# A four-layer graph network on one core: how the sums over the rows of nodes without edges are formed

## The edit

The sums are formed another way: over the nodes that have no edge (STATU, from the rows of the dense stage), plus the u of each node's last edge (STATE, as before). TU, UG, the gather of old u rows by GpSimd, the sums of the dense stage and of the old rows, and the steps of layer 2's chain that turned, masked and summed the old rows are gone. Between layer 0 and layer 1 a table of 0/1 columns (UM, stored as UMD) is built from MAP: 1 where a node has no edge. In layer 2 each pair also loads two blocks of 1000 node rows from T3 with their 0/1 columns; PE multiplies rows by columns in eight matmuls of two columns, ScalarE squares the rows in place, PE does eight more, and ScalarE copies the four resulting columns to STATU. These steps are counted by semaphores of their own, not by the lane's chain. The step lengths and lane offsets of the dense stage and of layer 2 in PACE are others.

```diff
@@ -56,16 +56,16 @@
-    "d1": ((0, 37, 241, 278),
...
+    "d1": ((0, 34, 281, 315),
...
-    "l2": ((0, 182, 273, 364),
...
+    "l2": ((0, 112, 227, 339),
...
@@ -110,10 +110,9 @@
-        UG = nc.dram_tensor("UG", (NQ, TE, 512), F32).ap()
...
-        TU = nc.dram_tensor("TU", (N, D), F32).ap()
...
+        UMD = nc.dram_tensor("UMD", (TE, NQ, 4 * J), F32).ap()
@@ -159,14 +158,16 @@
-        STATD = sb("STATD", [128, 2, NB])
...
-        STATF = sb("STATF", [128, 2, NQ])
+        STATU = sb("STATU", [128, 4, NQ])
+        UM = sb("UM", [TE, NQ, 4 * J])
+        UMQ = lanes("UMQ", 4 * J)
...
+        USUMS = MC[1][:, 128:130]
@@ -180,8 +181,8 @@
-        URING = [sb(f"URING{k}", [TE, 512]) for k in range(2)]
-        DTILE = [b[:, 512:1024] for b in BIG1]
+        UROWS = [(BIG1[l][:, 512:1024], BIG2[l][:, 0:512]) for l in range(L)]
+        MAPTILE = [b[0:MP, 0:W].bitcast(I32) for b in RW]
@@ -196,7 +197,7 @@
-        u_in, u_out = ([sem(f"{n}{l}") for l in range(2)] for n in ("u_in", "u_out"))
+        urows_in, urow_steps = ([sem(f"{n}{l}") for l in range(L)] for n in ("urows_in", "urow_steps"))
@@ -264,14 +265,14 @@
                    *elu_steps[1:], *ln_names(3), "res3", *ln_names(4), "outT2", "xr", "rows2", "xrb",
-                   *gate_steps, "u", "outT3", "us", "rows3", "uq")
+                   *gate_steps, "u", "outT3", "rows3")
         P1 = Phase("l1", *edges, "tT", "cat", "own", "hold0", "hold1", "logit", "lg", "leaky", "mc0", "mx0", "mc1",
...
                    *elu_steps[:-1], *ln_names(3), "res3", *ln_names(4), *out_steps)
-        P2 = Phase("l2", *edges, "tT", "cat", "own", "dT", "dm", "ds", "hold0", "dq", "hold1", "q", "qb", "kv", "qk", "vc", "logit", "lg",
+        P2 = Phase("l2", *edges, "tT", "cat", "own", "hold0", "hold1", "q", "qb", "kv", "qk", "vc", "logit", "lg",
                    "mc0", "mx0", "mc1", "mx1", "dr", "drn", "dw", "exp", "den0", "den1", "b", "wv", "s0", "s1",
@@ -280,7 +281,7 @@
-        for P_, n_ in ((P0, 2), (P1, 4), (P2, 2), (PD, 16), (P4, 4)):
+        for P_, n_ in ((P0, 2), (P1, 4), (P2, 2), (PD, 12), (P4, 4)):
             P_.stores, P_.credit = n_, n_
@@ -321,6 +322,7 @@
         HALF = (slice(0, 64), slice(64, 128))
+        UROW_STEPS, UROWS_DONE = 5, 4
@@ -485,11 +487,10 @@
                     store_rows_of(PD, l, node_rows(T2, b)[:, half], row_tile(ROWS[l], 2 * D)[:, half, :, D:2 * D])
-                    store_rows_of(PD, l, rows_in_order(TU, node_at(b, half)), row_tile(ROWS[l], 2 * D)[:, half, :, 0:D])
                     store(PD, l, XN[:, bass.ds(node_at(b, half), W)], H[l][hs, :])
...
-            run(PD, loadsD, "res1", ("rows1", stores1), ("uq", stores3))
+            run(PD, loadsD, "res1", ("rows1", stores1), ("rows3", stores3))
@@ -506,7 +507,13 @@
+            for k in range(4):
+                sp.wait_ge(map_moved[k], 16 * (NT // 4))
+            for k, b in enumerate(MAPTILE):
+                sp.dma_start(b, map_v[:, k * W:(k + 1) * W]).then_inc(pdma, 16)
             wait_phase_done(sp, P0)
+            sp.wait_ge(starts, 5)
+            sp.dma_start(UMD[:, :, :], UM[:, :, :]).then_inc(pdma, 16)
             first_credit(P1)
@@ -537,15 +544,26 @@
-            for k in range(2):
-                sp.wait_ge(u_out[k], 16 * (NQ // 2))
-
...
                 q = pair(i, l)
-                load_rows(P2, l, DTILE[l][0:TE, :], UG[q, :, :])
                 loads12(P2, i, l, q, own_x2, SAME, FIRST, NEGP)
-                for half, hs in enumerate(HALF):
-                    load(P2, l, S[l][2][hs, :], mask_of(LAST, 64, q, half))
+
+            def u_rows(i, l):
+
+                sp.wait_ge(urow_steps[l], (i * UROW_STEPS) + UROWS_DONE)
+                sp.nop(nofuse=True)
+                q = pair(i, l)
+                sp.dma_start(UMQ[l][0:TE, :], UMD[:, bass.ds(q, 1), :].rearrange("p n c -> p (n c)")).then_inc(urows_in[l], 16)
+                for k, o in enumerate(UROWS[l]):
+                    rows = node_rows(T3, q * 2 + k)
+                    for ps in PARTS:
+                        for half in range(2):
+                            sp.dma_start(o[ps].rearrange("p (h j c) -> p h j c", h=2, j=J)[:, half],
+                                         rows[ps, half, :, 0:D]).then_inc(urows_in[l], 16)
+
+            def more_u(i, l):
+                if not isinstance(i, int) or i + 1 < P2.n(l):
+                    u_rows(i + 1, l)
@@ -565,7 +583,11 @@
                 sp.sem_inc(turned_out[l], 16 * 4)
-            run(P2, loads2, "drn", ("u", turned2), ("um", more2), ("rowsu", lambda i, l: store_rows(P2, T3, i, l, 2 * D)))
+            sp.wait_ge(pdma, 16 * 21)
+            for l in range(L):
+                sp.sem_inc(urow_steps[l], UROWS_DONE)
+                u_rows(0, l)
+            run(P2, loads2, "drn", ("den0", more_u), ("u", turned2), ("um", more2), ("rowsu", lambda i, l: store_rows(P2, T3, i, l, 2 * D)))
@@ -742,22 +764,6 @@
-            def u_gather(n_):
-
-                if n_ >= 2:
-                    g.wait_ge(u_out[n_ % 2], 16 * (n_ // 2))
-                for h in range(2):
-                    for j in range(J):
-                        c = (2 * j + h) * D
-                        rows_to(u_in[n_ % 2], URING[n_ % 2][:, c:c + D], TU, DSTC, (NQ - 1 - n_) * J2 + h * J + j)
-                if n_:
-                    u_store(n_ - 1)
-
-            def u_store(n_):
-
-                g.wait_ge(u_in[n_ % 2], 16 * J2 * (n_ // 2 + 1))
-                g.dma_start(UG[NQ - 1 - n_, :, :], URING[n_ % 2][:, :]).then_inc(u_out[n_ % 2], 16)
-
@@ -769,8 +775,6 @@
                 gather(P1, l, TILE, D, T1, LASTC, NQ - 1 - n_)
-                u_gather(n_)
-            u_store(NQ - 1)
@@ -972,6 +976,15 @@
+            t.wait_ge(starts, 4)
+            for l in range(L):
+                t.wait_ge(P0.s[l], P0.end(l))
+            for k in range(2 * J):
+                last = t.transpose(PA[k // J][0:TE, k % J * MP:(k % J + 1) * MP],
+                                   MX[k // 2][0:MP, k % 2 * TE:(k % 2 + 1) * TE], IDN[0:MP, 0:MP])
+            last.then_inc(ptr, 1)
+            t.wait_ge(starts, 5)
+
@@ -1003,10 +1016,23 @@
+            def u_sums(P, i, l, place, bank_free, step, col):
+
+                if (yield P.place(place)):
+                    if not step:
+                        t.wait_ge(urows_in[l], i * (16 * 9) + 16 * 9)
+                    t.wait_ge(urow_steps[l], (i * UROW_STEPS) + (UROWS_DONE + step))
+                    after(P, i, l, bank_free, True)
+                    for c in range(2 * J):
+                        k, h, j = c // J, c // 2 % 2, c % 2 * 2
+                        m = (2 * h + k) * J + j
+                        last = mm(PB[l][:, W + col:W + col + 2], UROWS[l][k][0:TE, c % J * 128:(c % J + 1) * 128],
+                                  UMQ[l][0:TE, m:m + 2], c == 0, c == 2 * J - 1)
+                    last.then_inc(urow_steps[l], 1)
+
...
                 P = P2
-                yield from both_tiles(P, i, l, 16, 2 * J)
-                yield from pe(P, i, l, "own", lambda l: turn(PA[l], lambda j: DTILE[l][0:TE, j * 128:(j + 1) * 128]))
+                yield from both_tiles(P, i, l, 12, 2 * J)
                 yield from pe(P, i, l, "hold1", lambda l: mm(PA[l][:, 0:W], w_q, XD[l][:, :]))
@@ -1014,8 +1040,11 @@
                 yield from pe(P, i, l, "vc", lambda l: mm(PA[l][0:40, 0:W], HSEL[:, :], H[l][:, :]))
+                yield from u_sums(P, i, l, "mc0", "qk", 0, 0)
+                yield from u_sums(P, i, l, "dr", "qk", 3, 2)
                 def weights(l):
+                    t.wait_ge(urow_steps[l], (i * UROW_STEPS) + (UROWS_DONE + 5))
                     mm(PA[l][:, 0:W], B8[0:40, :], RW[l][0:40, W:2 * W])
@@ -1127,8 +1156,6 @@
                 yield from gate(P, i, l)
-                yield from sum_of(P, i, l, STATD, 0, MB, "u")
-                yield from sum_of(P, i, l, STATD, 1, MB, "us")
@@ -1166,12 +1193,17 @@
                 yield from each(P, i, l, "tT", on(XS), on(PA), ACT.Copy)
-                yield from sum_of(P, i, l, STATF, 0, Y, "dm")
-                yield from sum_of(P, i, l, STATF, 1, Y, "hold0")
                 yield from each(P, i, l, "q", on(Y), on(PA), ACT.Identity, bias=v["bq"])
...
                 yield from each(P, i, l, "logit", on(SQ, 40), on(PA, 40), ACT.Copy, scale=float(H2) ** -0.5)
+                if (yield P.place("mx0")):
+                    a.wait_ge(urow_steps[l], (i * UROW_STEPS) + (UROWS_DONE + 1))
+                    for o in UROWS[l]:
+                        a.activation(o[0:TE, :], o[0:TE, :], ACT.Square).then_inc(urow_steps[l], 1)
                 yield from each(P, i, l, "dw", lambda l: RW[l][0:40, :], lambda l: RW[l][0:40, :], ACT.Exp)
+                if (yield P.place("exp")):
+                    a.wait_ge(urow_steps[l], (i * UROW_STEPS) + (UROWS_DONE + 4))
+                    a.activation(STATU[:, :, bass.ds(pair(i, l), 1)], PB[l][:, W:W + 4], ACT.Copy).then_inc(urow_steps[l], 1)
```

(31 more changed lines are left out.)

## The program it belongs to

```python
def _L2_gnn_ref(x, edge_index, edge_attr, ...):
    q = (x @ Wq + bq).reshape(n, H, DH)
    ...
    out = jax.ops.segment_sum(alpha[:, :, None] * ve, dst, num_segments=n)
    out = out.reshape(n, d)
    x_r = x @ Wskip + bskip
    g = jax.nn.sigmoid(jnp.concatenate([out, x_r, out - x_r], axis=-1) @ Wbeta)
    out = g * x_r + (1.0 - g) * out
    mean = out.mean(axis=0)
    var = out.var(axis=0)
    out = (out - mean) * jax.lax.rsqrt(var + 1e-05) * gamma + beta_bn
    return jnp.where(out >= 0, out, 0.01 * out)
...
x = _layernorm(x + _L0_gnn_ref(...))
x = _layernorm(x + _L1_gnn_ref(...))
x = _layernorm(x + _L2_gnn_ref(...))
x = _layernorm(x + _L3_gnn_ref(...))
```

## Where the time went without the edit

| | |
|---|---|
| median of 3 runs | 6903.13 us (6897.47 to 6904.32) |
| the profiled execution | 6902.53 us, span 6900.6 us, mean granted clock 0.846 |
| busy share of the span | PE 83%, DVE 75%, ACT 52%, POOL 70% |
| DMA | 780.86 MB, 983017 packets, mean 113 GB/s |
| chain that ended last, by engine | PE 35%, DVE 25%, issue 15%, SPq 14%, ACT 7%, DMA 2% |

### One profiled run, no edit

How to read it: one execution, slowest core, us unless ns; L and a number is a source line. 1 busy time by engine, 2 the same in 40 slices (tenths; PEclk the granted TensorE clock), 3 DMA queues, 4 the chain that set the end, 5 groups by cost and what they waited for, 6 DMA issues and landing times.

```text
span 6900.6 us, 82809 instructions
## 1 busy us (share of the span) xinstructions
PE 5759.2 (83%) x14069; PEld 2356.0 (34%) x14069; DVE 5190.2 (75%) x7922; ACT 3583.4 (52%) x6256; POOL 4810.6 (70%) x3791
## 2 busy tenths in 40 slices
PE   4898998878967888888888887777777698878887
PEld 2444444434432222222222222333333244433333
DVE  3666666656758999999999995788888744458886
ACT  2888888875641222222222222344444387768886
POOL 4888888888878888888888810654444188877777
PEclk9999999989986677777777776777777799989999
DMA  2777777786542222222222211554544389975553
GB/s 62 188 185 187 184 189 187 186 145 118 118 92 44 50 47 49 49 49 48 49 50 48 49 26 25 135 131 131 136 127 129 87 212 215 217 171 113 111 120 71
DMA packets 983017, 780.86 MB, mean 113 GB/s; under 512 B 683389, under 2 KB 882567, under 8 KB 982844
## 3 DMA queue, kind: packets, MB, share of 16 engines
q1 hardware_dynamic: 791644, 611.76, 37.0%
q0 software_dynamic: 191200, 167.53, 12.5%
HBM read 417.82 MB, written 360.80 MB: 113 GB/s over the span
## 4 chain that ended last, share of the span: by engine, by line
PE 35%; DVE 25%; issue 15%; SPq 14%; ACT 7%; DMA 2%; DVEq 1%; POOL 1%; ACTq 0%; POOLq 0%
PE PA L841 21%; PE PB L841 12%; SPq L465 8%; DVE BIG L1338 5%; ACT SQ L1079 4%; DVE XD L1338 4%; SPq L450 3%; SPq L453 2%; DVE MX L1338 2%; DVE WD L1364 1%; DVE Y L1364 1%; DVE H L1364 1%; PE PA L926 1%; DMA UN<-MB 1%; DVE Y L1338 1%
## 5 line engine op out<-in xcount | busy, mean ns | idle before, releaser
L686 POOL DMA_INDIRECT TILE<-T,MAPV x800 | 1095.0, 1369 | 921.7 <-issue 527.4
L1079 ACT ACTIVATE SQ<-SQ 128x500 f32<-128x500 f32 (+2 forms) x1800 | 1091.8, 616 | 108.4 <-DVE SQ L1407 68.1
L1079 ACT ACTIVATE SQ<-PA,VEC 128x500 f32<-128x500 f32 x950 | 638.3, 672 | 705.5 <-PE PA L841 589.3
L841 PE MATMUL PA<-SQ,AVG 128*128 128x500 f32 x1200 | 693.1, 667 | 50.3 <-ACT SQ L1079 48.0
L702 POOL DMA_INDIRECT BIG<-T,MAPV x400 | 496.4, 1241 | 265.5 <-issue 265.5
L807 POOL DMA_INDIRECT out<-ROWS,SCATI x400 | 530.8, 1327 | 207.7 <-issue 119.7
L702 POOL DMA_INDIRECT BIG<-x,DSTI x400 | 506.3, 1266 | 188.3 <-issue 121.3
L702 POOL DMA_INDIRECT URING<-TU,DSTI x400 | 539.1, 1348 | 121.9 <-issue 119.2
L702 POOL DMA_INDIRECT MAPV<-MAP,SRCI x400 | 525.8, 1314 | 123.6 <-issue 121.3
L702 POOL DMA_INDIRECT BIG<-x,SRCI x400 | 506.0, 1265 | 121.9 <-issue 121.9
L733 POOL DMA_INDIRECT MAP<-MAPV,SCATI x400 | 504.2, 1261 | 122.0 <-issue 119.2
(11 more groups left out here) (279 smaller groups left out, 12012.4 us busy)
## 6 DMA issues: line engine op xcount, KB each, us to landing
T<-ROWS SPq DMA_DIRECT2D x150, 448.0 KB
MA<-MASKS SPq DMA_DIRECT2D x400, 125.0 KB
T<-ROWS SPq DMA_DIRECT2D x300, 112.0 KB
XD<-xT SPq DMA_DIRECT2D x200, 125.0 KB
XG<-BIG POOLq DMA_DIRECT2D x50, 500.0 KB
XN<-H SPq DMA_DIRECT2D x200, 125.0 KB
UN<-MB SPq DMA_DIRECT2D x200, 125.0 KB
MB<-MASKS SPq DMA_DIRECT2D x200, 125.0 KB
```

What stands on the lines that cost most here:

```text
L686: g.indirect_dma_start(tile[l][0:TE, c:c + cols], None, table, bass.IndirectOffsetOnAxis(index(q * J2 + h * J + j), 0)).then_inc(P.got[l], 16)
L841: return t.matmul(o, a, b, start=start, stop=stop)
L1079: a.activation(o(l), in_(l), f, **kw).then_inc(P.s[l], 1)
```

## Timing with the edit

Change in run time: +1.4%.

The changed kernel is slower: 6995.51 us median (6987.63 to 7004.78), a ratio of 1.0137 to the kernel before with a 95% interval of 1.0114 to 1.016, so 94 us more. The profiled execution has a span of 7003.0 us, 102.4 us more than the one of before.

The account below looks back on a forecast made before the run. Bounds: PE in the dense stage, POOL's gathers before layer 1 fills, DVE and PE together in layer 2. Terms -55 - 15 + 0 + 10 = -60 us gave 6845 us, between 6780 and 6915.

Parts of the forecast that it names:

- I set the two against each other: 0: Layer 2: DVE's saving, at most 34 us, and PE's 16 added matmuls less four transposes were taken to cancel: 0.
- About 10 us: Start of layer 2: loading the u rows of four lanes ahead of the first loads adds about 10 us.
- The gain of 34 us at most on DVE: Layer 2: DVE loses one operation of 0.67 us per pair, worth at most 34 us.
- Half of PE's wait for MB goes, -55 us: Dense stage: half of PE's wait for MB, about 110 us scaled to 1520 us, goes: -55 us.
- -15 us: Filling of layer 1, paced by POOL's gathers: with 16 instead of 24 per pair later lanes start sooner, -15 us.
- The building of the 0/1 columns: Before layer 1 fills: this work falls into the gap left by POOL's gathers and costs 0.
- The other side: Layer 2: 32 weight loads overflow PE's gaps and delay DVE, 2.2 us per pair, +110 us, about 6950 us; slower 0.18.

## Review

### Why the prediction was wrong

The forecast was 6845 us, faster by about 60; measured were 6995.51 us, slower by 1.37% (1.14 to 1.6%).

**The main cause.** In layer 2 each of the 50 pairs of edge blocks got two new burdens: 16 matmuls on PE, each in two records of a weight load and a matmul, so 32 records; and eight loads of node rows in the queue that issues the stage's direct loads and stores. The stretch from the first to the last row copy of the stage grew from 1112.3 to 1185.8 us, which is most of the 102 us by which the profiled execution got longer. With seven of eight matmuls left out the stretch was 1118.7 us, with the row loads left out 1137.8, with both out 1094.8, and the period per pair fell from 25.06 back to the 23.04 us of the kernel before. So by the stretch these matmuls cost 67 us alone, the loads 48 alone and both together 91; by the medians of the whole time it is 63, 48 and 85 us. Either way the two partly hide behind each other.

**The step that failed: "I set the two against each other: 0".** The prediction had the price of the matmuls nearly right (5.2 us of PE per pair; the trace shows 4.75) and saw that PE had some 4.9 us idle per pair. It then let the one fill the other. But that idle time was no free block: of 159 us idle in 700 us of the kernel before, 158 are waits for other engines. PE meets the steps of four lanes (four pairs in flight) in a fixed order, and a group of 16 new records stands in that order ahead of the matmuls of other lanes: in the chain of work that ended last, groups of 16 of these records take 1.7 to 3.2 us. PE's busy share rose only from 77% to 86% in 700 us, while DVE, which the prediction counted as the partner that would gain, fell from 88% to 79%. The granted clock in that stretch stayed where it was, 0.79 against 0.78, so the clock is not the reason. A matmul of two moving columns pays for a whole weight load: the added loads took 237 ns on average, as the row of these loads shows, and in the same 700 us loads of 128 columns took 192 to 221 ns over 40 partitions and 219 to 272 over 128, while loads of 40 columns over 128 partitions took 124 ns. That agrees in kind with the Trainium skill ("TensorE: Matmul & The Clock Gate", section "LDWEIGHTS (loading the stationary operand)"): the load takes its time by the columns of the stationary operand, not by its rows.

**A term that was missing: the issuing queue.** The prediction counted the row loads only once, as about 10 us at the start of the stage, and never as a cost per pair. Each of the eight loads holds the queue 0.770 us (median), 6.2 us per pair of 25. Before, the queue waited for the engines 240 of 700 us; after the change 77. The stores of layer 2's results are issued behind these loads and start late, and the scan on DVE that overwrites the buffer of one of them waits: 25.6 us in 28 pairs, and not at all without the row loads. It is the issuing, not the bytes: with as many bytes read as 250 runs of 2 KB in two loads of 0.268 us, instead of 2000 runs of 256 B in eight, the kernel took 6953.99 us, and the stretch, 1138.7 us, was that of no loads at all.

**The start of layer 2: mis-sized.** "About 10 us" was about 20: with the first rows issued behind the other first loads the median ratio fell from 1.0137 to 1.0109, 19 us, though the two intervals overlap (1.0114 to 1.016 and 1.0092 to 1.0126), and in the profiled executions the first row copy came 26 us sooner, 4 of which layer 1 had already brought. The first matmul had waited for 27 us of issue of rows that it doesn't use. The rest of the 38 us that the start of layer 2 lost was not isolated.

**The gain of 34 us at most on DVE** did not appear as time per pair: even with row loads and seven of eight matmuls left out the period per pair was 23.04 us, as before. What set the period then, and whether the squares on ScalarE, whose place was still filled there, ate the gain, was not tried and stays open.

**The dense stage: a smaller gain than forecast, and it was lost behind it.** "Half of PE's wait for MB goes, -55 us": the wait fell by more than that, from 59.5 to 14.6 us in 800 us, but the stage ended only 33 us sooner (its last copy at 1501.7 instead of 1534.9 us). Other waits of PE took its place: all that the profile lists add up to 76.1 us before and 70.5 after. In the same 800 us PE got through 2108 records instead of 2056, with 1% more busy time (728 against 722 us) and 345 instead of 351 ns per record; the granted clock was 1.00, all at 2.4 GHz, instead of a mean of 0.95. So a wait that goes is not a gain of its size.

What the prediction didn't ask was who sets the start of layer 1. It is GpSimd, whose gathers and scatters of the preparation run through the dense stage and layer 0 at their own pace, and it was so in the kernel before. There the last copy of layer 0 started at 2016.5 us and the first load of layer 1 was issued at 2020.7, while GpSimd ran on and came to its first gather for layer 1 at 2029.0. Its groups there, 1990 to 2045 us, show no wait for layer 0:

```profile
L702 POOL DMA_INDIRECT MAPV<-MAP,SRCI x16 | 19.3, 1204 | 6.9 <-issue 4.6 <-DMA MAP<-MAPV,SCATI 2.3
...
L686 POOL DMA_INDIRECT TILE<-T,MAPV x8 | 9.6, 1199 | 2.4 <-issue 2.4
```

The chain that ended last did not show it: from 1440 to 2020 us it ran over PE in the kernel before ("PE PA" 42.1%). After the change, with layer 0 out of the way, it is GpSimd's (shares by engine and line):

```profile
by line: POOL MAP L755 46.3%; issue 34.5%; DMA MAP<-MAPV,SCATI 15.1%; POOL MAPV L724 3.3%; POOLq L755 0.9%; POOLq L758 0.0%; POOLq L342 0.0%; POOLq L344 0.0%; POOLq L773 0.0%
```

GpSimd's first gather for layer 1 moved only from 2029.0 to 2020.0 us, the first matmul of layer 1 from 2043.1 to 2034.5. So the 40 us by which layer 0 ended sooner became 9. The "-15 us" for the filling of layer 1 did not come on top: from its first matmul to its last store landed it took 2253 us before and 2254 after. The building of the 0/1 columns did hide in the wait for those gathers, as forecast.

**The other side was seen but not believed.** The prediction's strongest way to be slower was that the weight loads do not fit into PE's gaps, 2.2 us more per pair, "+110 us, about 6950 us". It got a chance of 0.18. The period did grow by 2.02 us per pair, but only in part by the weight loads: without seven of eight matmuls it was 23.74 us, and without the row loads, which that way did not have, 23.89. And the time ended some 45 us above 6950, because it too counted on 70 us of gain ahead of layer 2, of which 8 came. The prediction's own figures, 5.2 us more for PE and four transposes less (0.7 us per pair in the kernel before) against 4.9 us of idle, left PE hardly any slack, and no row spoke for an even balance.

**The order of steps** that came with the change in layer 2 is not at fault: with the old step lengths and offsets there the kernel took 7030.89 us.

### What to carry to other kernels

Work that is moved out of a chain is not free because it has no successor: it is paid where its engine meets it in order, and in the queue that issues its transfers. Before adding loads, sum the time of the issuing instructions per round and compare it with the queue's waits; before adding many small matmuls, count weight loads at their own price and ask which operand should be the stationary one (the other choice was not tried here). And a gain in one stage is worth only what the next stage's other inputs let through: look in the profile of before for what releases its first instruction.

### What the hardware showed

A load's price in the issuing queue went neither by its bytes nor by its number of runs: at the start of layer 2 of the changed kernel, the row loads of 112 partitions (448 runs, 112 KB) took 0.62 to 0.63 us each and those of the remaining 13 partitions (52 runs, 13 KB) 0.83 to 0.87 us, while a load of 125 runs of 2 KB (250 KB) took 0.268 us. What sets this price no run here shows. For these row loads the queue, not the transfer engines, was the limit: the engines' busy share in 700 us of layer 2 was 0.48, less than the 0.50 of the kernel before.
